# Sending the last phase's expert results back to token order by scatters, and refining the tokens by halves

## What was changed

It does these things, all for phase 3 (h 1, it 2):

- **Slots carry a row number.** `slots1_1` has rows of 129 values in place of 128. The last is the row to which that slot's result goes in a new DRAM tensor in token order, `tokens2` (two rows per token, then 5,120 rows for spare slots). An early DMA of 5,120 single values fills the column for spare slots. In phase 1's scatters POOL now does first all 16 tiles with `k` = 0, waits until they have landed, adds 1 to the row numbers, and then does the 16 with `k` = 1. `Y1` gets rows of 130 values for that. In phase 1 DVE copies each group's row numbers to `IDX`, 128x4 per group.
- **POOL scatters results by groups.** In phase 3 SP's 10 stores go. POOL sends each finished tile of results to its rows in `tokens2` (`slots_back`): 4 indirect DMAs per group and 3 for the last (its 4th tile is always spare), 39 in all, beside the gathers of phase 2. The result buffers of phase 3 are 4 in place of 2.
- **SP loads tokens in order.** The 32 gathers of phase 3 go; 16 plain DMAs by SP (`load_tokens`, 128 KB each) fill the same 4 buffers of `G`, the first after all 39 scatters have landed.
- **Updates of phase 2 earlier:** 2 per step in steps 45 to 52.
- **Refinement by halves:** PE, ACT and DVE finish `f` = 0 to 3 before they begin `f` = 4. DVE does `refined(0..3)`, then the 16 updates of phase 3, then `refined(4..7)`.

```diff
-        UPDATES.setdefault(_at + 2 * _m // 3, []).append((_ph, _m))
+        UPDATES.setdefault(_at + (_m // 2 if _ph == 2 else 2 * _m // 3), []).append((_ph, _m))
...
+def slot_tiles(g):
+    return TILES - 1 if GROUPS[g][3] == TILES_H // TILES - 1 else TILES
+def result_buffer(g):
+    return g % 2 if GROUPS[g][1:3] != PHASES[3] else g % 4
...
+            sp.wait_ge(S["z_fill"], 16 * (Z_FILLS - 1))
+            sp.dma_start(X1d[1].rearrange("(p a) d -> p a d", p=P)[:, :, P], wl("spare"), allow_slow_non_contiguous=True)\
+                .then_inc(S["z_fill"], 16)
...
+            def load_tokens(m):
+                if m == 0:
+                    for a in range(4):
+                        sp.wait_ge(BACK[a], sent_back(a, NG))
+                n = 3 * HT + m
+                sp.wait_ge(S["v_up"], 2 * (n - 3))
+                src = Zd[0:2 * HT * P].rearrange("(p m k) d -> m p k d", m=HT, k=2)[m]
+                sp.dma_start(G[:, n % 4, :, 0:P], src).then_inc(ROWS_IN[n % 4], 16)
...
-                if is_e(s - 2):
+                if is_e(s - 2) and by_slots(s - 2):
                     store(s - 2)
...
+            def numbered(k, m):
+                if k == 1 and m == 0:
+                    pool.wait_ge(SC[1], 16 * HT)
+                    pool.tensor_scalar(Y1I[:, HT:2 * HT, P], wl("ids"), 1.0, None, ALU.add).then_inc(S["p_set"], 1)
+                    pool.wait_ge(S["p_set"], 6)
+                pool.indirect_dma_start(X1d[1], bass.IndirectOffsetOnAxis(ap=pos[:, 1, 2 * m + k:2 * m + k + 1], axis=0),
+                                        Y1I[:, HT + m, 0:P + 1], None).then_inc(SC[1], 16)
+            def slots_back(g):
+                i = GROUPS[g][3]
+                pool.wait_ge(S["v_el"], g + 1)
+                for j in range(slot_tiles(g)):
+                    at = TILES * i + j
+                    pool.indirect_dma_start(Zd, bass.IndirectOffsetOnAxis(ap=IDX[:, at:at + 1], axis=0),
+                                            UV[g % 4][:, j, 0:P], None).then_inc(BACK[g % 4], 16)
...
+            for m in range(4):
+                gather(2, m)
+            for s in range(last_group(2) + 1, NG + 2):
+                if s - 2 > last_group(2) and GROUPS[s - 2][0] == "E":
+                    slots_back(s - 2)
+                for ph, m in UPDATES.get(s, ()):
+                    if ph == 2 and m + 4 < HT:
+                        gather(2, m + 4)
...
+                if kind == "E" and (h, it) == (1, 1):
+                    dve.tensor_copy(IDX[:, TILES * i:TILES * (i + 1)], XS[:, e % 8, :, P])
...
-            for f in range(NSEQ):
-                if f < HSEQ:
-                    for j in range(TILES):
-                        update(3, TILES * f + j)
+            for f in range(HSEQ):
+                refined(f)
+            for m in range(HT):
+                update(3, m)
+            for f in range(HSEQ, NSEQ):
                 refined(f)
```

More of the change, by code:

```diff
@@ L86 @@
 PHASES = ((0, 1), (1, 1), (0, 2), (1, 2))
-Z_FILLS = 16
+Z_FILLS = 17
 GROUPS = []
@@ L155, with by_slots, stored, sent_back @@
     for _m in range(HT):
-        UPDATES.setdefault(_at + 2 * _m // 3, []).append((_ph, _m))
+        UPDATES.setdefault(_at + (_m // 2 if _ph == 2 else 2 * _m // 3), []).append((_ph, _m))
+def slot_tiles(g):
+    return TILES - 1 if GROUPS[g][3] == TILES_H // TILES - 1 else TILES
+def by_slots(g):
+    return GROUPS[g][0] == "E" and GROUPS[g][1:3] != PHASES[3]
+def result_buffer(g):
+    return g % 2 if GROUPS[g][1:3] != PHASES[3] else g % 4
+def stored(a, g):
+    return sum(16 for v in range(g) if by_slots(v) and v % 2 == a)
+def sent_back(a, g):
+    return sum(16 * slot_tiles(v) for v in range(g) if GROUPS[v][0] == "E" and not by_slots(v) and v % 4 == a)
 def need(eng, sem, value):
@@ L368, in build @@
         YOUT = [S["y_out0"], S["y_out1"]]
+        BACK = [S[f"back{n}"] for n in range(4)]
+        ROWS_IN = [S[f"row_in{n}"] for n in range(4)]
         XSL = [S[f"xs{n}"] for n in range(4)]
@@ L628, in _ @@
             ones_row(1)
-            for m in range(HT):
-                need(pool, S["v_el"], 3 * m // 4 - 1)
-                scatter(1, m)
+            for k in (0, 1):
+                for m in range(HT):
+                    need(pool, S["v_el"], (3 * m // 4 + 3 * HT // 4 * k) // 2 - 1)
+                    numbered(k, m)
             def gather(ph, m):
@@ L647, in _ @@
                 pool.tensor_tensor(tiles(X, t), tiles(X, t), rows(fbiw), ALU.add).then_inc(S["d_xb"], 1)
-            for ph, (h, it) in enumerate(PHASES):
-                done = [g for g in EXP_G if g <= last_group(ph)]
+            for ph in range(3):
                 for a in (0, 1):
-                    pool.wait_ge(YOUT[a], 16 * sum(g % 2 == a for g in done))
+                    pool.wait_ge(YOUT[a], stored(a, last_group(ph) + 1))
+                if ph == 2:
+                    break
                 for m in range(HT + 4):
@@ L1105, in elements @@
                 dve.wait_ge(S["v_c"], n + 1)
-                out = sum(GROUPS[v][0] == "E" and v % 2 == g % 2 for v in range(g))
-                if out:
-                    dve.wait_ge(YOUT[g % 2], 16 * out)
+                if result_buffer(g) < 2:
+                    need(dve, YOUT[g % 2], stored(g % 2, g))
+                need(dve, BACK[g % 4], sent_back(g % 4, g))
                 if it == 1:
@@ L1400, in _ @@
             act.wait_ge(S["r_v"], ROUTED - 1)
-            act.activation(th, dd, ACT.Tanh, scale=0.5).then_inc(S["r_th"], 1)
+            act.activation(th, dd, ACT.Tanh, scale=0.5).then_inc(S["k_sw"], 1)
             def soft(b):
@@ L1477, in f_gelu @@
                         .then_inc(S["f_g"], 1)
[L1479 to L1483, removed]
+            for a in (0, HSEQ):
+                for f in range(a, a + HSEQ + 1):
+                    if f < a + HSEQ:
+                        f_evacuate(f)
+                    if f > a:
+                        f_gelu(f - 1)
         @block.tensor
@@ L1982, in f_second @@
                 last.then_inc(S["f_2"], 1)
[L1984 to L1990, removed]
+            for a in (0, HSEQ):
+                for f in range(a, a + HSEQ + 2):
+                    if f < a + HSEQ:
+                        f_turn(f)
+                    if a < f <= a + HSEQ:
+                        f_first(f - 1)
+                    if f >= a + 2:
+                        f_second(f - 2)
 def pack_early(i):
```

58 lines of the change are left out of this document (38 added, 20 removed).

## The program it belongs to

```
logits = gelu(x @ router_w1 + b) @ router_w2 + b        # 8 experts, the best 2 per token
for it in (1, 2):                                       # x: integrated, v: velocity, v = 0 at first
    ctrl_sh = gelu([x, v] @ shared_w1 + b) @ shared_w2 + b
    ctrl_e  = gelu([x, v] @ expert_w1[e] + b) @ expert_w2[e] + b      # e: each of the token's 2 experts
    v_next  = sigmoid(a) * v - softplus(b) * (x - mu);  x_next = x + 0.1 * sigmoid(g) * v_next
    x, v    = x + halt * (mix of the shared and the 2 expert results - x), v likewise
out = x0 + integration_weight * (gelu(x @ refine_w1 + b) @ refine_w2 + b)
```

## Where the time went without the edit

| | us |
|---|---|
| median of 3 runs | 1049.1 |
| lowest, highest | 1048.46, 1050.41 |
| the profiled execution, its own time | 1049.75 |
| span of the profiled execution | 1047.9 |
| busy: PE, DVE, ACT, POOL | 807.8, 687.4, 588.8, 488.3 |

### Its profile

One profiled execution on the slowest core, in us unless ns is written; L12 is line 12 of the kernel. 1 busy time (PEld: TensorE's weight loads), 2 busy tenths in 40 slices (PEclk: granted clock), 3 DMA queues, 4 the chain that ended last, 5 costly groups with the idle time before them and its releaser, 6 DMA issues.

```text
span 1047.9 us, 13321 instructions
## 1 busy us (share of the span) xinstructions
PE 807.8 (77%) x3960; PEld 574.9 (55%) x3960; DVE 687.4 (66%) x1599; ACT 588.8 (56%) x1075; POOL 488.3 (47%) x423
## 2 busy tenths in 40 slices
PE   7799996587888768887999667576666887787746
PEld 4587885344444436766777445455535653554424
DVE  6622233558878867466566678789578688868634
ACT  5744444444544227565756258867675887588412
POOL 1411202336544754315336855747765775433172
PEclk9999998699999979999999778878898999899778
DMA  9910000000000000000001324466565755553122
GB/s 346 426 78 2 0 1 1 0 1 1 0 1 1 0 1 1 1 1 1 1 1 38 124 80 137 147 182 183 189 204 177 235 161 150 175 145 92 48 73 81
DMA packets 71491, 91.31 MB, mean 87 GB/s; under 512 B 18688, under 2 KB 57600, under 8 KB 69376
## 3 DMA queue, kind: packets, MB, share of 16 engines
q1 hardware_dynamic: 61040, 64.73, 18.9%
q0 software_dynamic: 10240, 25.18, 7.9%
q10 hardware_dynamic: 144, 0.59, 0.2%
HBM read 44.33 MB, written 46.14 MB: 86 GB/s over the span
## 4 chain that ended last, share of the span: by engine, by line
PE 43%; DVE 21%; ACT 21%; issue 8%; DMA 4%; POOL 4%; POOLq 0%; ACTq 0%; DVEq 0%
PE PS L1920 4%; PE PS L1694 3%; DMA KEEP<-moved,small 3%; PE PS L1582 3%; PE PS L1776 3%; PE PS L1553 3%; DVE TEMP_R L1003 3%; PE PS L1793 3%; PE PS L1662 3%; PE PS L1891 3%; PE PS L1902 2%; ACT KEEP L1361 2%; PE PS L1543 2%; ACT TEMP_R L1360 2%; POOL KEEP L640 2%
## 5 line engine op out<-in xcount | busy, mean ns | idle before, releaser
L640 POOL DMA_INDIRECT KEEP<-moved,small x128 | 130.5, 1019 | 128.2 <-issue 44.5
L583 POOL DMA_INDIRECT slots<-KEEP,small x128 | 133.4, 1042 | 71.9 <-issue 32.9
L1902 PE MATMUL PS<-TEMP,KEEP 128*128 x320 | 106.1, 470 | 15.3 <-ACT TEMP L1417 15.3
L1920 PE MATMUL PS<-KEEP,TEMP 128*64 128x128 f32 x480 | 69.1, 300 | 47.7 <-ACT KEEP L1444 30.1
L1417 ACT ACTIVATE TEMP<-PS 128x512 f32<-128x512 f32 (+2 forms) x92 | 51.2, 561 | 96.0 <-DVE TEMP L1069 95.7
L1920 PEld LDWEIGHTS PS<-KEEP,TEMP 128*64 128x64 f32 x480 | 58.4, 151 | 66.8 <-ACT KEEP L1444 36.0
L1776 PE MATMUL PS<-TEMP_R 128*128 128x512 f32 x288 | 76.7, 412 | 16.7 <-POOL TEMP_R L605 9.7
L533 POOL TENSOR_TENSOR KEEP<-KEEP 128x1024 f32<-128x1024 f32 x32 | 63.7, 2004 | 51.8 <-PE PS L1694 49.9
L1902 PEld LDWEIGHTS PS<-TEMP,KEEP 128*128 128x128 f32 x320 | 61.3, 206 | 38.9 <-issue 24.3
L1069 DVE COPY TEMP<-PS 128x256 f32<-128x256 f32 (+1 forms) x92 | 43.1, 478 | 56.1 <-PE PS L1902 37.5
L1891 PE MATMUL PS<-WL,KEEP 128*128 128x257 f32 (+1 forms) x128 | 50.9, 542 | 34.3 <-ACT TEMP L1417 24.0
(11 more groups left out here) (254 smaller groups left out, 1959.6 us busy)
## 6 DMA issues: line engine op xcount, KB each, us to landing
slots<-LX SPq DMA_DIRECT2D x14, 1024.0 KB, 24.8
moved<-LX SPq DMA_DIRECT2D x20, 512.0 KB, 3.0
TEMP<-slots SPq DMA_DIRECT2D x20, 512.0 KB, 5.2
TEMP<-experts SPq DMA_DIRECT2D x80, 64.5 KB
TEMP<-slots SPq DMA_DIRECT2D x20, 256.0 KB, 3.4
moved<-LX SPq DMA_DIRECT2D x20, 256.0 KB, 2.8
TEMP<-early SPq DMA_DIRECT2D x1, 2765.0 KB, 12.1
TEMP<-experts SPq DMA_DIRECT2D x80, 32.5 KB
```

The lines of the kernel that those rows point to most:

```text
L583: pool.indirect_dma_start(dst, bass.IndirectOffsetOnAxis(ap=pos[:, h, 2 * m + k:2 * m + k + 1], axis=0), src, None).then_inc(SC[h], 16)
L640: pool.indirect_dma_start(G[:, n % 4, k, 0:w], None, src, bass.IndirectOffsetOnAxis(ap=pos[:, h, 2 * m + k:2 * m + k + 1], axis=0))\
L1902: last = pe.matmul(o, hT[:, e % 3, P * j:P * (j + 1)], EW2[:, bass.ds(at[j], n)], start=True, stop=True)
L1920: last = pe.matmul(PS[0:EHID, bank, part], W1[:, e % 4, j, 1 + EHID * a:1 + EHID * (a + 1)], xTs[:, x % 2, a, part], start=a == 0, stop=a ...
```

## Timing with the edit

Change in run time: -0.81%.

| | before | after |
|---|---|---|
| median of 5 runs, us | 1049.1 | 1040.02 |
| lowest, highest, us | 1047.17, 1050.58 | 1039.24, 1042.76 |
| ratio, 95% interval | | 0.9919 [0.9903, 0.9934] |
| profiled execution: span, us | 1047.9 | 1038.2 |

The change is faster by 9.1 us. 14.6 us were forecast, so the sign and the range held, and 5.5 us are missing. The profile shows where: not in phase 3.

A forecast was written before the change was run, and what follows sets the result against it. POOL's issue of 32 gathers bounds the tail. Last scatter 999.1, first update 1004.3, plus 13.65 gives last update 1017.9, 14.6 us earlier, 15.4 behind it unchanged: median 1034.5 us, range 1028.5 to 1042.

The forecast's parts named there:

- net delay of DVE: Phase 3: after DVE's wait in step 52, half is made good, so the last result comes 3.7 us late (0 to 7.4).
- rest: From the last phase-3 update to the end of the span: remaining refinement and write of the result, unchanged at 15.4 us.
- rival 2: Step 52's wait is not made good: results and first half's refinement shift 7.4 us, 3.8 less gain, 1038.5 us; chance 0.18.
- POOL's queue: Phase 3: 51 indirect DMAs from 931.9, 1.36 us each while DVE works, then 1.25; last scatter starts at 999.1.
- rival 1: POOL bounds phase 3: each indirect DMA waits for a DVE element instruction, 1.94 us a step, 1064 us; chance 0.05.
- The wait in step 52: DVE waits up to 7.4 us for the gather of phase 2's last tile (15); half, 3.7 us, is made good.
- The loads: SP's 16 token loads land in 2.9 us each (2.3 to 4.1), their latency bounding the 16 updates at 13.65 us.
- rival 3: Token loads take the place of the gathers: at 6.5 us landing the last update stays at 1032.5, 1049 us; chance 0.04.
- DVE's own queue: `refined(0)` to `refined(3)` stand ahead of phase 3's updates and end at 1004.4 with the delay, level with the loads.
- Behind the last update nothing changes: After phase 3's last update the order stays and takes 15.4 us; a possible microsecond lost and one gained count zero.
- What it adds elsewhere. Each at nothing: Row-number column, wait between scatter halves (at most 1.5 us), DVE copies (at most 3.5), 516-byte rows, SP's queue: nothing each.
- The rule against this change: DVE two-input and POOL SBUF-reading instructions block each other, descriptors use the shared port; so phase 3's scatters would stretch.

The follow-up runs named there:

- e7: Changed kernel with phase 2's gathers ahead of the scatters in each step of POOL's last phase: 1041.76 us, ratio 0.9906 to the kernel before.
- e1: Changed kernel without POOL's eight adds of the refinement's bias row to X (output lacks that term): 1030.88 us, ratio 0.9833.
- e2: Kernel before without the same eight POOL adds of the bias row to X (output lacks that term): 1044.57 us, ratio 0.9961.
- e4: Changed kernel with the eight POOL adds kept together but moved behind the first four gathers of phase 1: 1041.56 us, ratio 0.9938.
- e12: Kernel before with the refinement by halves alone, its last phase still gathering: 1051.39 us, ratio 1.0016.
- e6: Changed kernel with three phase-2 updates to a step in place of two, adds where they were: 1041.24 us, ratio 0.9898.
- e8: Changed kernel with the refinement in the old order on PE, ACT and DVE, scatters and token loads kept: 1042.91 us, ratio 0.9926.
- e5: Changed kernel with the eight POOL adds placed where DVE idles, two at a time at most: 1032.23 us, ratio 0.9812.
- e9: Changed kernel with the eight POOL adds in place, each waiting for the end of the one before: 1037.53 us, ratio 0.9891.
- e3: Changed kernel with the eight adds moved behind phase 2's gathers of tiles 5, 7 and 9, three, three and two: 1037.95 us, ratio 0.9899.

## Afterwards

### Why the prediction was right, and where it was short

Set 6.5 us off for the late start of phase 3, and the forecast's sum is met nearly term by term, though one term only because two errors cancel (the net delay of DVE, below).

| term | forecast | measured |
|---|---|---|
| first scatter | 931.9 | 938.41, less 6.5: 931.9 |
| POOL's step | 1.25 to 1.36 | 1.336 |
| net delay of DVE by group 55, from the waits of steps 51 and 52 | 3.7 (0 to 7.4) | 4.2 |
| last scatter starts | 999.1 | 1005.21, less 6.5: 998.7 |
| landing, to SP's first load | 2.3 | 2.5 (1007.70) |
| landing of a token load | 2.9 | 2.3 |
| first update | 1004.3 | 1010.65, less 6.5: 1004.15 |
| 16 updates | 13.65 | 12.55 |
| rest | 15.4 | 15.0 |

The 5.5 us that are missing add up so: 6.5 of late start, less 0.15 up to the first update, 1.1 for the updates and 0.4 for the rest; and the 0.65 that the forecast took off because the profiled execution before stood over its median, while the one after is the median. That the time still fell into the range is luck: its upper part was meant for slow loads and for rival 2, and neither came.

SP's loads by line give the first load and the landings (min, median, max):

```profile
L503 SPq DMA_DIRECT2D KEEP<-tokens x16: 359/360/469, 1007.7 to 1019.9; - x16
...
DMA to landing us min/median/max: 2.1/2.3/2.8
```

- **POOL's queue** held, and rival 1 (1.63 us a step) is excluded: 1.336, with no gap from the first scatter to the last.
- **The wait in step 52** came, 3.18 and 1.68 us, with 1.00 in step 51 ahead of it. Of these 5.9 us 4.2 were left at group 55, so under a third was made good and not half; the net is near the forecast because the waits were shorter than the 7.4. On the path it cost little, as the forecast had it: e7 takes most of it away and gains nothing that can be measured, because POOL's queue then sets the first update.
- **The loads** replaced nothing of the gain (rival 3 falls), and the updates were a little faster than the forecast since a load lands in 2.3 us.
- **DVE's own queue**, `refined(3)` level with the loads: so it was within a microsecond. `refined(3)` ends at 1010.73 (1010.04 + 0.69) and the loads would have let the first update start at some 1009.9 (the estimate at e7).
- **Behind the last update nothing changes** held in size only. The chain leaves DVE behind the eighth update, and PE sets the rest: the loss and the gain that I set at zero together cancel to 0.4 us.
- **The step that failed is "What it adds elsewhere. Each at nothing".** It costed the moved instructions one by one, and the wait between the scatter halves indeed cost only 0.45 us (last scatter at 670.06 against 669.61), or 0.9 with the 0.4 by which this execution is ahead there. It did not ask who runs beside the instructions that stay. POOL's adds cost the changed kernel 9 us (e1) and the kernel before 4 (e2); the 5 us between them match the shortfall of 5.5, as far as these intervals go.
- **The rule against this change** was weighed for the scatters alone. Rows 9 had its sign: 1.64 us in place of 0.70. The Trainium skill (page "SBUF — State Buffer", section "Who interferes with whom") says that of a DVE instruction with two SBUF inputs and a POOL instruction that reads SBUF the one that comes second is blocked for the whole of the first, and that the order of issue decides who blocks. The blocking is there in the traces: DVE instructions of 0.69 us take 1.64 beside single adds, or 1.88 once. But it goes beyond a single instruction: 9.30 us are eight POOL instructions, and there the measurement decides. That the order decides is not shown: in e4 DVE's row begins ahead of the adds and ends behind them, and in e12 as in the changed kernel the adds begin ahead of DVE's copy and its two-operand work, and yet e12 takes turns. From this section the prediction also took it that the scatters would stretch. That was a misreading: the section infers that a `tensor_tensor` takes only the read side of the shared port pair, and that the descriptors need the write side. The trace agrees in that nothing stretches: the longest of the 50 steps took 1.76 us.

What stays open: why the kernel before takes turns without such a wait. Its profile and that of e12 take turns, those of the changed kernel, e6, e7 and e8 all have the one instruction of 9.30 to 9.32 us, with the same eight adds behind the same kind of scatter. By these six profiles something in the change tipped it, and no run separated which part did. The adds and DVE's rows beside them in e12:

```profile
672.71 12.55 POOL L647 TENSOR_TENSOR X<-X,LX 128x512 f32<-128x512 f32 x8
```

```profile
673.85 0.69 DVE L1069 COPY TEMP<-PS 128x512 f32<-128x512 f32 x1 [3.70 <-PE PS L1904]
674.58 1.19 DVE L1074 SCALAR_TENSOR_TENSOR TEMP<-TEMP 128x512 f32<-128x512 f32 x1
675.69 1.75 DVE L1102 SCALAR_TENSOR_TENSOR TEMP<-TEMP,LX 128x512 f32<-128x512 f32 x1
```

### What to carry to other kernels

A row of element instructions on POOL that nobody waits for is not free: beside DVE work with two SBUF operands it cost some 9 us in one kernel and 4 in the other, with the same adds at the same place of the queue. Put such instructions one or two at a time where DVE has nothing to do (e5), or let POOL wait between them (e9, a third of e5's gain at group 45), and look at them again whenever a change moves the timing around them. When one engine's queue sets the end (51 DMAs here), a wait removed on another engine can just move to a later row, as in e7.

### What was not expected of the hardware

- A VectorE instruction of 0.69 us lasted 9.30 us behind eight POOL adds of 1.22 us each (9.80 / 8), 10.50 in e4, and to the end of each run of two or three adds in e3. In these kernels POOL's next add went ahead of the waiting DVE each time.
- With one semaphore wait between the adds the two engines alternated: 1.63 to 1.75 us for six of DVE's instructions, 1.63 per add (13.00 / 8). The adds together took 3.2 us longer, and DVE started ten instructions in their 13.00 us, against two in the 9.80 without the wait.
- Indirect DMAs on POOL showed nothing of the kind: 1.336 us a step beside DVE work (1.76 at most), 1.25 without.
